# Looked-up tables laid out in 128 parts with three buffers, one-hots on DVE chunk by chunk, and another order of the PE work, in a DLRM interaction tower

**Profile.** The page is one execution under the profiler, slowest core; times in us unless marked ns, Lnnn a source line. Parts: engine busy times, 40 slices in busy tenths (PEclk is TensorE's granted clock), DMA queues, the critical chain, the costliest instruction groups (busy, mean ns, idle before and its releaser), DMA issues.

```text
span 170.6 us, 3498 instructions
## 1 busy us (share of the span) xinstructions
PE 101.7 (60%) x1512; PEld 83.6 (49%) x1512; DVE 61.3 (36%) x102; ACT 78.4 (46%) x131; POOL 83.5 (49%) x81
## 2 busy tenths in 40 slices
PE   0009870599049782311111899526999957995895
PEld 0007550477037561111000898416889956875773
DVE  2539383737374503000000494004993017004400
ACT  3025675792577849000000187310994706555532
POOL 5877887788778878777772078750000000000000
PEclk9999999569956999555555599965999999999999
DMA  1744464459444474443111011620000000000000
GB/s 43 162 152 149 157 207 158 146 175 248 150 149 155 155 210 154 149 168 124 57 51 31 4 46 39 173 82 4 4 0 0 4 4 0 4 0 8 0 4 0
DMA packets 6649, 15.04 MB, mean 88 GB/s; under 512 B 2085, under 2 KB 2585, under 8 KB 6634
## 3 DMA queue, kind: packets, MB, share of 16 engines
q1 hardware_dynamic: 4330, 10.09, 17.7%
q0 software_dynamic: 2304, 4.72, 10.6%
HBM read 14.81 MB, written 0.00 MB: 87 GB/s over the span
## 4 chain that ended last, share of the span: by engine, by line
PE 42%; issue 23%; DMA 22%; ACT 5%; DVE 5%; SPq 0%; DVEq 0%; ACTq 0%
DMA tab<-in_tbl 22%; PE turned L338 12%; PE h1p L382 12%; PE gram L357 11%; PE turned L322 3%; DVE prod L277 2%; ACT feat L466 2%; PE h2p L394 2%; DVE low L549 1%; ACT high L441 1%; PE h2p L404 1%; PE h1p L370 1%; ACT distance L452 1%; PE turned L382 1%; ACT h L487 1%
## 5 line engine op out<-in xcount | busy, mean ns | idle before, releaser
L306 POOL DMA_INDIRECT rows<-in_tbl,ids_sb x72 | 82.6, 1147 | 29.9 <-issue 21.3
L338 PE MATMUL turned<-onehot,high 125*128 125x512 f32 (+1 forms) x88 | 24.0, 425 | 28.6 <-ACT high L441 13.8
L357 PE MATMUL gram<-feat 128*27 128x27 f32 x1024 | 18.8, 207 | 34.6 <-issue 33.8
L357 PEld LDWEIGHTS gram<-feat 128*27 128x27 f32 x1024 | 14.5, 119 | 39.1 <-issue 37.7
L542 DVE TENSOR_TENSOR onehot<-idl,rownr 125x1536 fp32r<-125x1536 int32 (+2 forms) x24 | 30.3, 1311 | 8.8 <-DMA idl<-in_ids_looked 6.8
L338 PEld LDWEIGHTS turned<-onehot,high 125*128 125x128 f32 x88 | 17.1, 233 | 32.9 <-issue 14.5
L277 ACT COPY prod<-picked 32x48 f32<-32x48 f32 (+3 forms) x30 | 7.6, 253 | 45.0 <-DVE picked L565 44.7
L562 DVE COPY picked<-gram 128x224 f32<-128x224 f32 x8 | 3.1, 392 | 64.7 <-PE gram L357 64.7
L441 ACT CAST high<-tab 125x1024 fp32r<-125x1024 f32 (+1 forms) x10 | 11.3, 1134 | 25.2 <-DMA tab<-in_tbl 23.8
L549 DVE TENSOR_TENSOR low<-tab,high 125x1024 fp32r<-125x1024 f32 (+1 forms) x10 | 13.3, 1330 | 23.2 <-ACT high L441 23.2
L466 ACT COPY feat<-turned 128x512 f32<-128x512 f32 (+2 forms) x19 | 21.3, 1144 | 0.3 <-PE turned L322 0.3
(11 more groups left out here) (30 smaller groups left out, 43.3 us busy)
## 6 DMA issues: line engine op xcount, KB each, us to landing
tab<-in_tbl SPq DMA_DIRECT2D x6, 500.0 KB
tab<-in_tbl SPq DMA_DIRECT2D x4, 625.0 KB
idl<-in_ids_looked SPq DMA_DIRECT2D x6, 250.0 KB
rows<-in_tbl,ids_sb POOLq DMA_INDIRECT x72, 5.2
wp<-in_w_pairs SPq DMA_DIRECT2D x4, 256.0 KB
wd<-in_w_dense SPq DMA_DIRECT2D x1, 512.0 KB
w2s<-in_w SPq DMA_DIRECT2D x1, 512.0 KB
idl<-in_ids_looked SPq DMA_DIRECT2D x4, 125.0 KB
```

The costliest lines, as they stand in the source:

```text
L306: pool.indirect_dma_start(out=rows[:, t % 2, g, :], out_offset=None, in_=gathered[g], in_offset=bass.IndirectOffsetOnAxis(ap=ids_sb[:, t, ...
L338: last = nc.tensor.matmul(turned[:, n % TBANKS, looked_samples(e)], part[0:LP[e], e % 2, c, :], onehot[0:LP[e], e % 2, c, looked_samples(e ...
L357: last = nc.tensor.matmul(gram[j * ROWS:j * ROWS + C, n % GBANKS, q * C:(q + 1) * C], sample, sample, start=True, stop=True, tile_position ...
```

**Old kernel.**

- median of 3 runs: 173.16 us (172.98 to 176.86)
- profiled execution: 172.4 us, span 170.6 us
- PE busy: 101.7 us, 60% of the span
- POOL (GpSimd) busy: 83.5 us, 49%
- ACT busy: 78.4 us, 46%
- DVE busy: 61.3 us, 36%
- table loads: 500 KB x6, 625 KB x4
- look passes, products with the high part, L338: x88, 24.0 us, 425 ns each
- one-hots on DVE, L542: x24, 30.3 us, 1311 ns each
- mean granted clock of PE: 0.85

**Computes.**

```python
e = jnp.stack([tbl_0[ids[:, 0]], tbl_1[ids[:, 1]], ...], axis=1)     # 512 x 26 x 128, float32
sd = jnp.einsum('bfd,bd->bf', e, dense)
ss = jnp.einsum('bfd,bgd->bfg', e, e)
iu, ju = jnp.triu_indices(26, k=1)
z = jnp.concatenate([dense, sd, ss[:, iu, ju]], axis=1)
h = jnp.concatenate([z, dense], axis=1)                              # 512 x 607
h = jnp.maximum(h @ W_top1 + b_top1, 0.0)                            # 512 wide
h = jnp.maximum(h @ W_top2 + b_top2, 0.0)                            # 256 wide
y = h @ W_top3
```

**Change tried.**

- The looked-up tables are padded with zero rows in the host's layout, so that each fills 128 partitions of 8 or 10 rows (before: 125 partitions).
- `tab` has three buffers (before: two); small loads are placed at other steps of the queue.
- All one-hots are made on DVE, one chunk per instruction, by comparing the ids with one float row number per partition (before: up to three chunks per instruction, against a broadcast row number, and two chunks on ACT by square and relu). The low part is made two chunks at a time.
- PSUM: `turned` has two banks (before: three), and a spare bank takes an output of the last tile.
- ACT does the whole spread of tiles 0 to 2 (before: 4 of 16 copies, and 12 on DVE); the last tile keeps its shares.
- The list of steps is another: looks 7, 8 and 9, the layers and the spread stand at other places.

```diff
-    TBANKS = 3
+    TBANKS = 2
+    TABS = 3
     SPREAD = [(j, i) for j in range(QUAD) for i in range(QUAD)]
-    DVE_SHARE = [[12]] * LAST + [[5, 9]]
-    CH = [-(-table.shape[0] // P) for table in looked]
-    LP = [table.shape[0] // c for table, c in zip(looked, CH)]
-    assert all(c * p == table.shape[0] for table, c, p in zip(looked, CH, LP))
-    ACT_CHUNKS = 2
-    DVE_CHUNKS = 3
+    DVE_SHARE = [[0]] * LAST + [[5, 9]]
+    CH = [table.shape[1] for table in looked]
+    PIECES = [[slice(c, min(c + (4 if f == 0 else 5), n)) for c in range(0, n, 4 if f == 0 else 5)]
+              for n, f in zip(CH, FROM)]
+    LOW_CHUNKS = 2
+    ROWNR_AT = {}
+    for n in sorted(set(CH)):
+        ROWNR_AT[n] = sum(ROWNR_AT)
...
-    START = [("build", 0), ("build", 1), ("copy_dense",), ("look", 0), ("build", 2)]
+    START = [("build", 0), ("build", 1), ("look", 0), ("build", 2)]
     AFTER = {
         (0, 0): [("look", 1), ("build", 3)],
-        (0, 1): [("look", 2), ("build", 4)],
+        (0, 1): [("look", 2), ("copy_dense",), ("build", 4)],
         (0, 2): [("look", 3), ("build", 5)],
-        (0, 3): [("look", 4)],
-        (0, 4): [("look", 5), ("sum_dense",), ("build", 6)],
-        (1, 1): [*DENSE(0), ("products", 0)],
-        (1, 2): [("look", 6), ("build", 7)],
-        (1, 3): [*LAYER1(0)],
-        (1, 4): [("layer2", 0), ("products", 1), ("build", 8)],
-        (2, 0): [*DENSE(1), ("layer3", 0), ("look", 7), ("build", 9), *LAYER1(1)],
-        (2, 1): [("look", 8)],
-        (2, 2): [("look", 9)],
-        (2, 3): [*DENSE(2), ("products", 2)],
-        (3, 0): [("layer2", 1)],
-        (3, 1): [("layer1", 2, 0), ("layer3", 1)],
-        (3, 2): [("layer1", 2, 1)],
-        (3, 3): [("dense", 3, 0)],
-        (3, 4): [("dense", 3, 1), ("products", 3), ("layer2", 2), ("layer1", 3, 0), ("layer3", 2),
-                 ("layer1", 3, 1), ("layer2", 3), ("layer3", 3)],
+        (0, 3): [("look", 4), ("build", 6)],
+        (0, 4): [("look", 5), ("sum_dense",)],
+        (1, 0): [*DENSE(0)],
+        (1, 1): [("products", 0), ("look", 6), ("spread", 0), ("build", 7)],
+        (1, 2): [*LAYER1(0), ("build", 8)],
+        (1, 3): [("look", 7), ("layer2", 0), ("build", 9)],
+        (1, 4): [("layer3", 0), *DENSE(1), ("look", 8), ("products", 1), ("look", 9), ("spread", 1)],
+        (2, 0): [*LAYER1(1)],
+        (2, 1): [("layer2", 1)],
+        (2, 2): [("layer3", 1), *DENSE(2)],
+        (2, 3): [("products", 2), ("spread", 2)],
+        (3, 0): [],
+        (3, 1): [*LAYER1(2)],
+        (3, 2): [("layer2", 2), *DENSE(3)],
+        (3, 3): [("layer3", 2)],
+        (3, 4): [("products", 3), ("spread", 3), *LAYER1(3), ("layer2", 3), ("layer3", 3)],
...
-        idl = sb("idl", [P, 3, B], I32)
-        rownr = {c: sb(f"rownr_{c}", [P, c], I32) for c in sorted(set(CH))}
-        rownr_f = {c: sb(f"rownr_f_{c}", [P, c]) for c in rownr}
-        one = sb("one", [P, 1])
-        distance = sb("distance", [P, ACT_CHUNKS, B])
+        idl = sb("idl", [P, TABS, B], I32)
+        rownr = sb("rownr", [P, sum(ROWNR_AT)], I32)
+        rownr_f = sb("rownr_f", [P, sum(ROWNR_AT)])
         onehot = sb("onehot", [P, 2, max(CH), B], F32R)
-        tab = sb("tab", [P, 2, max(CH), D])
+        tab = sb("tab", [P, TABS, max(CH), D])
...
         turned = psum("turned", [P, TBANKS, 512])
+        spare = psum("spare", [P, 512])
...
             def load_table(e):
-                if e >= 3:
-                    sp.wait_ge(onehot_ready, dve_builds(e - 2))
-                    sp.wait_ge(distance_ready, e - 2)
+                if e >= TABS:
+                    sp.wait_ge(onehot_ready, onehots(e - TABS + 1))
                 samples = looked_samples(e)
-                sp.dma_start(idl[0:LP[e], e % 3, samples],
-                             ids_looked[e:e + 1, samples].to_broadcast([LP[e], B - samples.start])
+                sp.dma_start(idl[:, e % TABS, samples],
+                             ids_looked[e:e + 1, samples].to_broadcast([P, B - samples.start])
                              ).then_inc(idl_in[e], 16)
-                if e >= 2:
-                    sp.wait_ge(low_ready, e - 1)
-                sp.dma_start(tab[0:LP[e], e % 2, 0:CH[e]],
-                             looked[e].rearrange("(p c) d -> p c d", c=CH[e])).then_inc(tab_in[e], 16)
+                if e >= TABS:
+                    sp.wait_ge(low_ready, e - TABS + 1)
+                sp.dma_start(tab[:, e % TABS, 0:CH[e]], looked[e]).then_inc(tab_in[e], 16)
...
-                if e == 1:
+                if e == 2:
                     sp.dma_start(xT[:], x_T).then_inc(x_in, 16)
                 elif e == 3:
                     sp.dma_start(wd2[:], w_dense).then_inc(wd_in, 16)
                     sp.dma_start(first[:], first_column).then_inc(first_in, 16)
-                elif e == 5:
+                elif e == 4:
                     for k in range(KT):
                         sp.dma_start(wp[:, k], w_pairs[:, k]).then_inc(wp_in, 16)
-                elif e == 7:
+                elif e == 5:
...
                     pe.wait_ge(ready, e + 1)
-                    for c in range(CH[e]):
-                        if part is high and c == CH[e] - ACT_CHUNKS:
-                            pe.wait_ge(onehot_ready_act, e + 1)
-                        elif part is high and c < CH[e] - ACT_CHUNKS and c % DVE_CHUNKS == 0:
-                            pe.wait_ge(onehot_ready, dve_builds(e) + c // DVE_CHUNKS + 1)
-                        last = nc.tensor.matmul(turned[:, n % TBANKS, looked_samples(e)], part[0:LP[e], e % 2, c, :],
-                                                onehot[0:LP[e], e % 2, c, looked_samples(e)],
-                                                start=(part is high and c == 0),
-                                                stop=(part is low and c == CH[e] - 1))
+                    for nr, piece in enumerate(PIECES[e]):
+                        if part is high:
+                            pe.wait_ge(onehot_ready, onehots(e) + nr + 1)
+                        for c in range(piece.start, piece.stop):
+                            last = nc.tensor.matmul(turned[:, n % TBANKS, looked_samples(e)],
+                                                    part[:, e % 2, c, :], onehot[:, e % 2, c, looked_samples(e)],
+                                                    start=(part is high and c == 0),
+                                                    stop=(part is low and c == CH[e] - 1))
...
-                pe.wait_ge(prod_ready_dve, t + 1)
+                if t == LAST:
+                    pe.wait_ge(prod_ready_dve, 1)
...
-                nc.scalar.copy(high[0:LP[e], e % 2, 0:CH[e], :], tab[0:LP[e], e % 2, 0:CH[e], :]
-                               ).then_inc(high_ready, 1)
-            def build_onehot(e):
-                act.wait_ge(idl_in[e], 16)
-                if e >= 1:
-                    act.wait_ge(onehot_ready_act, e)
-                samples = looked_samples(e)
-                for a in range(ACT_CHUNKS):
-                    c = CH[e] - ACT_CHUNKS + a
-                    last = nc.scalar.activation(distance[0:LP[e], a, samples], idl[0:LP[e], e % 3, samples],
-                                                ACT.Square, bias=rownr_f[CH[e]][0:LP[e], c:c + 1], scale=-1.0)
-                last.then_inc(distance_ready, 1)
-                if e >= 2:
-                    act.wait_ge(turn_done, pass_nr["look", e - 2] + 1)
-                act.wait_ge(distance_ready, e + 1)
-                nc.scalar.activation(onehot[0:LP[e], e % 2, CH[e] - ACT_CHUNKS:CH[e], samples],
-                                     distance[0:LP[e], :, samples],
-                                     ACT.Relu, bias=one[0:LP[e]], scale=-1.0).then_inc(onehot_ready_act, 1)
+                nc.scalar.copy(high[:, e % 2, 0:CH[e], :], tab[:, e % TABS, 0:CH[e], :]).then_inc(high_ready, 1)
...
-                for c in range(0, CH[e] - ACT_CHUNKS, DVE_CHUNKS):
-                    chunks = slice(c, min(c + DVE_CHUNKS, CH[e] - ACT_CHUNKS))
-                    shape = [LP[e], chunks.stop - c, B - samples.start]
-                    of_samples = idl[0:LP[e], e % 3, samples].rearrange("p (o s) -> p o s", o=1).to_broadcast(shape)
-                    of_rows = rownr[CH[e]][0:LP[e], chunks].rearrange("p (c o) -> p c o", o=1).to_broadcast(shape)
-                    nc.vector.tensor_tensor(onehot[0:LP[e], e % 2, chunks, samples], of_samples, of_rows,
-                                            ALU.is_equal).then_inc(onehot_ready, 1)
+                for piece in PIECES[e]:
+                    for c in range(piece.start, piece.stop):
+                        number = ROWNR_AT[CH[e]] + c
+                        last = nc.vector.tensor_scalar(onehot[:, e % 2, c, samples], idl[:, e % TABS, samples],
+                                                       rownr_f[:, number:number + 1], None, ALU.is_equal)
+                    last.then_inc(onehot_ready, 1)
```

(63 more changed lines are left out.)

**Outcome.** Change in run time: +19.4%.

The changed kernel takes 210.97 us (median of 10 runs, 205.96 to 213.65), against 173.26 us for the kernel before. The ratio is 1.194, 95% interval [1.186, 1.201]: slower by 19%. The profiled execution took 205.15 us, its span is 203.3 us, and its mean granted clock is 0.757 (before 0.85).

The account below looks back on a forecast made before the run. The prediction took table loads (22.3% of the chain) and slow PE issue (23.3%) to bound the first 95 us. Its terms: 173 - 7.5 - 5 - 4 + 1 = 157.5 us, between 145 and 169.

Parts of the forecast that it names:

- the longer spread on ACT gives back about 1 us: Spread copies of tiles 0 to 2, all on ACT: their longer duration was to add about 1 us.
- The forecast's term for the new order: Looks 7 and 8 placed before tile 1's products: some 4 us of looks were to fill idle time.
- The term for the slow issue in tile 1's products: Tile 1's products, starting when the last fetches are nearly over, were to lose most of their drip, about 5 us.
- the loads of 125 partitions drove the DMA engines only in part: Table loads: 125 partitions reach only part of the engines, 47% busy at 162 GB/s, against 95% and 241 for 128.
- an earlier start of the products brings little: Tile 0's products: starting near 46 instead of 62.4 us saves less than 16 us; slow issue stays until GpSimd pauses.
- PE free near 87 us instead of 94.5: End of tile 0's products: fetches pause at about 84 instead of 91 us with less table traffic, saving 7.5 us.
- The strongest way to slower: Place-bound drip, fetches slowed by denser loads, sixteen ACT copies and two banks delaying later tiles: near 177 us; slower 0.07.

**Why the prediction was wrong.**

The forecast was 157.5 us, faster; the kernel takes 210.97 us. By the ratio to the kernel before, 1.194, it counts as about 206 us in the differences below.

**Main cause: PE now waits for the spread of the pairs, and then runs the first layer at the low clock.** The change gave all 16 spread copies of tiles 0 to 2 to ACT, put them behind the eviction of a look in tiles 0 and 1, and in tiles 1 to 3 took away layers and looks that PE had between the products and the first layer. So PE stands idle for 4.9, 4.8, 3.7 and 2.8 us ahead of the four first layers. The granted clock, 1.00 (2.4 GHz) in the first layers of before, is 0.50 (1.2 GHz) in tile 0's, behind 4.9 us without work, and the layer takes 9.25 instead of 5.09 us. Up to 94.4 us, where tile 0's products flow again in both kernels, they are level, and 32.8 us are lost behind it; 14.4 us of longer waits and 13.3 us of slower layers are 27.7 us of that. Undone step by step, with all the rest of the change in place: DVE's 12 copies back gives 192.3 us; ACT's copies ahead of the look's eviction too, 187.7 us (186.0 at the lowest); second and third layers back between products and first layer in tiles 2 and 3 as well, 178.6 us. The other way round, list and share of the spread alone, on the kernel before with the two banks that they need, take 208.9 us.

**The step that failed: "the longer spread on ACT gives back about 1 us".** The forecast gives no working for it; it is near the difference in length alone, 4.7 us on ACT against 2.75 us on both engines, and that would hold if PE had other work meanwhile. The new list left PE almost none, and what a wait costs is the wait and the half clock behind it. The spread was worth about 20 us (about 206, less about 186 with share and place undone). The forecast's term for the new order, 4 us of looks in time that was idle, had the wrong sign for the same reason: the list opened idle time elsewhere, and putting two layers back between products and first layer in tiles 2 and 3 won about 8 us. The term for the slow issue in tile 1's products, 5 us less, had the right sign: they took 7.3 us (128.0 to 135.3) instead of 9.4 (108.8 to 118.2). The diff showed `spread`, then one turn, then `LAYER1`, and the trace of before showed what stood there earlier; the question that was not asked is, for each wait of PE, what it has to do until then.

**Borne out: the loads of 125 partitions drove the DMA engines only in part.** With 128, the loads run at 317 GB/s and 91% busy instead of 162 GB/s and 47%, and the table loads left the chain. The third buffer came with it, and no run changes the partitions alone; but the first table, which waits for no buffer, is also in at 6.9 us instead of 11.8. The Trainium skill (DMA: Bandwidth & Descriptors, "Why a DMA increments its semaphore by 16 and not by 1") says that such a load is dealt to the largest number of engines up to 16 that divides its slowest dimension on both sides, here the partitions: 16 for 128, and, worked out from it as an estimate, 5 for 125. The trace agrees in kind, with 47% busy against 91%; no run here counted engines.

**Right in kind: an earlier start of the products brings little, since PE issues slowly while GpSimd's fetches run.** The products of tile 0 start at 50.2 instead of 62.4 us (forecast: 46), and flow again at 94.4 instead of 94.5. With the fetches of tile 2 held back, the slow stretch fell from 44.2 to 13.4 us, and a new one appeared later under the held fetches; that kernel took 198.9 us. With only the data side changed (128 parts, three buffers, one-hots by chunk on DVE, two banks for turns), the kernel takes 1.011 [1.000, 1.022] times the time of before: together they gain nothing.

**Mis-sized: PE free near 87 us instead of 94.5, 7.5 us saved.** Measured 0.1 us. The run of fetches was to end at 84 us with less table traffic beside it; it ended at 88.0 us instead of 90.7. Such a fetch comes every 1.25 us (0.95 + 0.30) even when nearly nothing else moves, so there was little to win once the tables were in. And PE needed 6.4 us after the last fetch to flow again (94.4), where it had needed 3.8.

**The strongest way to slower**, near 177 us by the forecast, named the right ones among its parts (sixteen copies on ACT, each later tile held up), but left out the clock. Its other parts did not make the loss: the late fetches come every 1.25 us in both kernels, the slow issue ends with the fetches and not with a place in PE's instructions, and the two banks are in the kernel that takes 1.011 times the time of before.

Two things stay open. With the spread's share and place and the fillers of tiles 2 and 3 back, the kernel still takes 1.032 [1.021, 1.042] times the time of before, about 2% more than with the whole old list; no run gives the cause. And it is open why PE issues slowly under fetches. The profile shows only "issue", with no semaphore behind it. The Trainium skill (Runtime: NRT & Kernel Launch, "Instruction fetch mechanics") says that each sequencer refills its instructions in 16 KiB blocks by a DMA queue of its own, mostly hidden. This kernel's profile shows an instruction queue (12 packets, 0.20 MB), and a refill starved by the fetches would fit both the bursts between gaps and the free run some time after a pause. No run here separates this from another cause.

**What to carry to other kernels.**

Price a piece of work on a helper engine by what the main engine has to do until it is done, not by its length: an idle wait of 4 to 5 us on TensorE was here paid nearly twice, once as the wait and once as the 4 us that the next layer took longer at half clock. When steps are reordered, keep a filler between the products and the layer that needs them in every tile, the last ones too. And before a load is made faster, look for what ends the stretch behind it: an earlier start into a stretch that ends with something else brings nothing.

**What the runs showed of the hardware that was not expected.**

- While GpSimd's indirect fetches run one after another for long, TensorE's issue decays: in the changed kernel from 32 products at once, to one or two per 1.4 us, to one weight load and one product per 2.8 us, with the DMA engines only 20% busy (52 GB/s). It recovers 3 to 6.5 us after the last fetch, in all eight kernels. It hits looks and layers as well as the small products: with the fetches held back, a look and the start of a second layer. The stretches of the changed kernel that hold its slow issue and its recovery:

```profile
50.20:88.00 37.80, 4.50 (x55) 2.63 (x54) 0.00 (x0) 1.17 (x1) 28.65 (x31) 0.52 0.20 52
88.00:94.40 6.40, 1.14 (x7) 0.61 (x7) 0.00 (x0) 0.00 (x0) 0.02 (x1) 0.50 0.03 10
```

- Without any fetches, long runs of small products still have gaps of 1.9 to 2.7 us of "issue", in both kernels. Two of the changed kernel:

```profile
164.23 0.50 PE L314 MATMUL gram<-feat 128*27 128x27 f32 x24 [2.66 <-issue]
...
185.86 1.06 PE L314 MATMUL gram<-feat 128*27 128x27 f32 x103 [2.11 <-issue]
```
